# First stage of a vision tower on one core: gate and hidden products as float16 parts, in another order of steps

**Profile.** The page is one execution under the profiler, slowest core; times in us unless marked ns, Lnnn a source line. Parts: engine busy times, 40 slices in busy tenths (PEclk is TensorE's granted clock), DMA queues, the critical chain, the costliest instruction groups (busy, mean ns, idle before and its releaser), DMA issues.

```text
span 872.2 us, 23224 instructions
## 1 busy us (share of the span) xinstructions
PE 815.9 (94%) x9479; PEld 646.6 (74%) x9504; DVE 691.0 (79%) x2398; ACT 323.5 (37%) x549; POOL 434.5 (50%) x247
## 2 busy tenths in 40 slices
PE   7989999989999988948999999999999999999878
PEld 5747778747778856636887887877878878778767
DVE  1767672757674579999999999999999999999980
ACT  0343221343222144424074263452650743534530
POOL 0112221213222135766686677658665856676671
PEclk9999999999999999968999999999999999999989
DMA  9900006700001050000000000000000000000000
GB/s 342 425 36 0 19 37 269 313 1 0 18 36 56 1 206 13 3 2 15 25 3 15 27 13 10 20 14 26 3 15 26 9 8 27 13 15 3 14 15 13
DMA packets 14259, 45.86 MB, mean 53 GB/s; under 512 B 1872, under 2 KB 10704, under 8 KB 12624
## 3 DMA queue, kind: packets, MB, share of 16 engines
q1 hardware_dynamic: 13152, 44.05, 13.2%
q10 hardware_dynamic: 1008, 0.42, 0.2%
HBM read 33.19 MB, written 11.27 MB: 51 GB/s over the span
## 4 chain that ended last, share of the span: by engine, by line
PE 74%; DVE 15%; issue 8%; ACT 1%; POOL 1%; another core or an unknown queue 1%; DVEq 0%; POOLq 0%; ACTq 0%
PE ps L963 20%; PE ps L844 15%; PE ps L792 11%; PE ps L810 7%; PE ps L950 7%; PE ps L921 7%; DVE top_i L1245 3%; DVE arena L1328 2%; PE ps L771 2%; DVE top_v L1238 2%; PE ps L873 2%; PE ps L755 1%; DVE arena L1240 1%; DVE arena L1342 1%; PE ps L831 1%
## 5 line engine op out<-in xcount | busy, mean ns | idle before, releaser
L844 PE MATMUL ps<-arena 128*128 128x256 f16 x1728 | 200.4, 275 | 2.1 <-ACT arena L653 1.3
L963 PE MATMUL ps<-arena 128*128 128x256 f16 x1728 | 201.0, 275 | 1.5 <-DVE arena L1351 1.5
L963 PEld LDWEIGHTS ps<-arena 128*128 128x128 f16 x1728 | 167.3, 99 | 31.1 <-issue 10.6
L844 PEld LDWEIGHTS ps<-arena 128*128 128x128 f16 x1728 | 168.0, 99 | 29.6 <-issue 6.5
L543 POOL TENSOR_TENSOR arena<-arena 128x512 f16<-128x512 f32 x96 | 131.0, 1402 | 80.0 <-ACT arena L662 80.0
L528 POOL TENSOR_TENSOR exps<-row_exp,exps_in 128x56 f32<-128x56 f32 x18 | 166.9, 9274 | 1.4
L653 ACT ACTIVATE arena<-ps,act_scale 128x512 f32<-128x512 f32 x144 | 98.7, 686 | 81.4 <-PE ps L844 79.8
L792 PE MATMUL ps<-arena 128*128 128x384 f32 x336 | 111.4, 487 | 4.4 <-ACT arena L596 4.4
L471 POOL TENSOR_TENSOR rstd<-var_eps,neg_half 128x3 f32<-128x3 f32 x24 | 20.5, 854 | 184.6 <-DVE var_eps L1071 184.6
L662 ACT ACTIVATE arena<-arena 128x512 f16<-128x512 f32 x96 | 68.6, 777 | 84.7 <-DVE arena L1342 83.9
L792 PEld LDWEIGHTS ps<-arena 128*128 128x128 f32 x336 | 62.6, 190 | 47.1 <-ACT arena L596 6.8
(11 more groups left out here) (141 smaller groups left out, 956.0 us busy)
## 6 DMA issues: line engine op xcount, KB each, us to landing
arena<-in_patches SPq DMA_DIRECT2D x4, 1152.0 KB, 13.4
arena<-in_up SPq DMA_DIRECT2D x1, 4096.0 KB, 28.0
up_parts_dram<-arena SPq DMA_DIRECT2D x1, 4096.0 KB, 12.0
arena<-in_down SPq DMA_DIRECT2D x1, 4096.0 KB, 12.8
arena<-up_parts_dram SPq DMA_DIRECT2D x1, 4096.0 KB, 12.2
arena<-in_patches SPq DMA_DIRECT2D x6, 384.0 KB, 15.1
resid_dram<-arena SPq DMA_DIRECT2D x6, 384.0 KB, 2.3
feat_dram<-arena SPq DMA_DIRECT2D x6, 384.0 KB, 2.8
```

The source lines that it names most:

```text
L844: ins = nc.tensor.matmul(ps[:, q % 2, b * GT:(b + 1) * GT], down_parts[:, 2 * q + b, w, c * EA:(c + 1) * EA], parts[:, x, c * GT:(c + 1) * ...
L963: ins = nc.tensor.matmul(ps[:, 7, r * DIM:(r + 1) * DIM], act_parts[:, par, b, r * P:(r + 1) * P, x], up_parts[:, b, w, :], start=(b == 0 ...
```

**Starting point.**

| what | before |
|---|---|
| median of 3 runs | 872.96 us |
| the profiled execution | 873.96 us |
| its span | 872.2 us |
| TensorE products busy | 815.9 us (94%) |
| VectorE busy | 691.0 us (79%) |
| GpSimd busy | 434.5 us (50%) |
| ScalarE busy | 323.5 us (37%) |
| chain that ended last | TensorE 74%, VectorE 15%, issue 8% |

**Task.**

```python
h = patches(x) @ tok_W.T + tok_b + pos            # (64, 36, 768) -> (64, 36, 256)
n = layernorm(h)
# attention part: a gated scan over the 36 tokens of each image
y = layernorm(n) * g1 + b1
a, b, c = sigmoid(y @ Wa + ba), tanh(y @ Wb + bb), sigmoid(y @ Wc + bc)
state = a * state + (1 - a) * b                   # step by step over the tokens, from 0
n = n + c * state
z = layernorm(n) * g2 + b2
h = h + n + gelu(z @ W1 + bm1) @ W2 + bm2         # hidden size 1024
# product-key experts on layernorm(h): batch-normed queries, top 8 of 64 x 64 keys in 8 heads,
# down rows, gelu, softmax weights, up rows
h = h + experts(layernorm(h))
```

**Patch.** The gate weights and the first hidden weights are scaled by powers of two and written as two float16 parts each, once, at the start. The normalised columns of each block are scaled into one wide float32 buffer, copied to a first float16 part on ScalarE, and their remainder is made on VectorE. Each output is then six float16 products (first by first, first by second, second by first, for two chunks) instead of two float32 ones. The second block has a set of gates of its own. The orders `STEPS` and `ROW_STEPS` change, and four turnings are put inside other steps (`INSIDE`). The table maximum moves from the second scan's block to the first M step, the table groups from 3, 5, 0 to 0, 6, 2 behind the M steps. GpSimd's residual bases move behind the last of the C steps. The loop over the two halves is written out on GpSimd, ScalarE, TensorE and VectorE.

```diff
-STEPS = [("Y", 0), ("Y", 1), ("tG", 0), ("Y", 2), ("tG", 1), ("G", 0), ("tG", 2), ("G", 1), ("C", 0),
-         ("G", 2), ("tM", 0), ("C", 1), ("Ma", 0), ("tM", 1), ("Mb", 0), ("T", 0), ("C", 2), ("Ma", 1), ("tM", 2),
-         ("Mb", 1), ("tF", 0), ("Ma", 2), ("S", 0), ("Mb", 2), ("R", 0), ("tF", 1), ("R", 1), ("tF", 2),
-         ("R", 2)]
-
-ROW_STEPS = [("Y", 0), ("Y", 1), ("Y", 2), ("G", 0), ("G", 1), ("C", 0), ("G", 2), ("C", 1), ("C", 2),
+STEPS = [("Y", 0), ("Y", 1), ("Y", 2), ("tG", 0), ("tG", 1), ("G", 0), ("G", 1), ("tG", 2), ("C", 0), ("G", 2),
+         ("tM", 0), ("Ma", 0), ("C", 1), ("Mb", 0), ("C", 2), ("tM", 1), ("Ma", 1), ("tM", 2), ("Mb", 1), ("tF", 0),
+         ("T", 0), ("Ma", 2), ("S", 0), ("Mb", 2), ("R", 0), ("tF", 1), ("R", 1), ("tF", 2), ("R", 2)]
+
+INSIDE = {("tG", 0): ("Y", 2, 1), ("C", 1): ("Ma", 0, 4), ("C", 2): ("Mb", 0, 1), ("tM", 1): ("Mb", 0, 2)}
+
+ROW_STEPS = [("Y", 0), ("Y", 1), ("Y", 2), ("G", 0), ("C", 0), ("G", 1), ("G", 2), ("C", 1), ("C", 2),
              ("M", 0), ("M", 1), ("M", 2)]
...
+COL_PRODUCTS = [(x, v, c) for x, v in ((0, 0), (0, 1), (1, 0)) for c in range(DC)]
...
-        w_gate = carve(DC, 3, DIM)
-        w_mlp1 = carve(DC, HID)
+        w_gate = carve(2, DC, 3 * DIM, dt=F16)
+        w_mlp1 = carve(2, DC, HID, dt=F16)
...
-        cols = carve(2, DC, BLK)
+        cols = carve(2, 2, DC * BLK, dt=F16)
...
+        gates_2 = hidden.rearrange("p a b -> p (a b)")[:, 0:3 * DC * BLK] \
+            .rearrange("p (g e n) -> p g e n", g=3, e=DC)
+        gate_set = [gates, gates_2, gates]
+        raw_w, part_w = [raw_gate, raw_mlp1], [w_gate, w_mlp1]
...
+            sp.dma_start(raw_gate, t["w_gate"].rearrange("p c g n -> p c (g n)")).then_inc(s_gatew, 16)
             sp.dma_start(patches[:, 1], t["patches"][1]).then_inc(s_patch[1], 16)
-            sp.dma_start(w_gate, t["w_gate"]).then_inc(s_gatew, 16)
+            sp.dma_start(raw_mlp1, t["w_mlp1"]).then_inc(s_mlp1, 16)
             sp.dma_start(patches[:, 2], t["patches"][2]).then_inc(s_patch[2], 16)
-            sp.dma_start(w_mlp1, t["w_mlp1"]).then_inc(s_mlpw, 16)
             sp.dma_start(w_mlp2, t["w_mlp2"]).then_inc(s_mlpw, 16)
             sp.dma_start(table_in, t["up"]).then_inc(s_tab, 16)
-            sp.dma_start(w_q, t["w_q"]).then_inc(s_qw, 16)
...
+                def base(k):
+
+                    pool.wait_ge(s_h2, hf * BPH + BPH)
+                    a = resid[:, k]
+                    pool.tensor_tensor(a, a, embed[:, k], ALU.add).then_inc(s_pool, 1)
+                    pool.wait_ge(s_pool, hf * BPH + k + 1 + chain[0])
+                    pool.tensor_tensor(a, a, mlp_bias.unsqueeze(1).to_broadcast([P, BT, DIM]), ALU.add) \
+                        .then_inc(s_base, 1)
+
...
+            def scale_weights(m, c):
+
+                act.wait_ge(s_wscale, m + 1)
+                nc.scalar.activation(raw_w[m][:, c, :], raw_w[m][:, c, :], ACT.Identity,
+                                     scale=w_sc[:, m, c:c + 1]).then_inc(s_wwide, 1)
+
+            def first_weights(m, c):
+
+                act.wait_ge(s_wwide, 2 * m + c + 1)
+                nc.scalar.activation(part_w[m][:, 0, c, :], raw_w[m][:, c, :], ACT.Copy).then_inc(s_whi, 1)
+
+            for c in range(DC):
+                scale_weights(0, c)
+                first_weights(0, c)
...
-            with act.Fori(0, HALVES) as hf:
+            for hf in range(HALVES):
...
+                        if hf * COLS_USES + n:
+                            act.wait_ge(s_collo, hf * COLS_USES + n)
                         for c in range(DC):
-                            ins = nc.scalar.activation(cols[:, n % 2, c, :], col_slot(c), ACT.Identity,
-                                                       bias=col_par[:, g + 1, c:c + 1],
-                                                       scale=col_par[:, g, c:c + 1])
+                            ins = nc.scalar.activation(col_wide[:, c * BLK:(c + 1) * BLK], col_slot(c), ACT.Identity,
+                                                       bias=col_sc[:, g + 1, c:c + 1],
+                                                       scale=col_sc[:, g, c:c + 1])
                         ins.then_inc(s_colsb, 1)
+                        act.wait_ge(s_colsb, hf * COLS_USES + n + 1)
+                        nc.scalar.activation(cols[:, n % 2, 0, :], col_wide, ACT.Copy).then_inc(s_colhi, 1)
                     elif kind == "G":
...
+                        if k != 1:
+                            act.wait_ge(s_state, hf * BPH + (1 if k == 0 else 2))
...
-                            nc.scalar.activation(gates[:, g, e, :], out_slot(OUT_USE[kind, k] + n),
+                            nc.scalar.activation(gate_set[k][:, g, e, :], out_slot(OUT_USE[kind, k] + n),
                                                  ACT.Tanh if g == 1 else ACT.Sigmoid,
-                                                 bias=gate_bias[:, g, e:e + 1]).then_inc(s_outf, 1)
...
                     elif kind == "Ma":
+                        if k == 0:
+                            act.wait_ge(s_state, hf * BPH + 3)
...
-                                                 bias=hid_bias[:, n:n + 1]).then_inc(s_outf, 1)
+                                                 bias=hid_bias[:, n:n + 1],
+                                                 scale=w_out[:, 1:2]).then_inc(s_outf, 1)
...
+                def inside(*place):
+
+                    for (kind, k), where in INSIDE.items():
+                        if where == place:
+                            if kind == "C":
+                                turn_back(k)
+                            else:
+                                turn(normed, kind, k, s_hn if kind == "tG" else s_h2)
...
+                    if (kind, k) in INSIDE:
+                        continue
...
-                            for c in range(DC):
-                                w = w_gate[:, c, n // DC, (n % DC) * P:(n % DC + 1) * P] if kind == "G" \
-                                    else w_mlp1[:, c, n * P:(n + 1) * P]
-                                ins = nc.tensor.matmul(out_slot(OUT_USE[kind, k] + n), w, cols[:, n_c % 2, c, :],
-                                                       start=(c == 0), stop=(c == DC - 1))
+                            for m, (x, v, c) in enumerate(COL_PRODUCTS):
+                                if n == 0 and x and not c:
+                                    pe.wait_ge(s_collo, hf * COLS_USES + n_c + 1)
+                                ins = nc.tensor.matmul(out_slot(OUT_USE[kind, k] + n), w[:, v, c, n * P:(n + 1) * P],
+                                                       cols[:, n_c % 2, x, c * BLK:(c + 1) * BLK],
+                                                       start=(m == 0), stop=(m == len(COL_PRODUCTS) - 1))
                             ins.then_inc(s_out, 1)
...
+            def weight_scale(m):
...
+                dve.wait_ge(s_wall, m + 1)
+                one = slice(m, m + 1)
...
+                V.tensor_scalar(w_out[:, one], w_pow[:, one], 2.0 ** -14, None, ALU.mult)
+                link(V.tensor_scalar(w_up[:, one], w_inv[:, one], 2.0 ** 13, None, ALU.mult))
+                V.tensor_scalar(w_sc[:, m, :], col_down[:, m, :], w_up[:, one], None, ALU.mult).then_inc(s_wscale, 1)
...
+
+            def weight_rests(m, c):
+
+                dve.wait_ge(s_whi, 2 * m + c + 1)
+                V.tensor_tensor(part_w[m][:, 1, c, :], raw_w[m][:, c, :], part_w[m][:, 0, c, :], ALU.subtract) \
+                    .then_inc(s_wlo, 1)
+
+            def mlp_row(c):
+
+                dve.wait_ge(s_mlp1, 16)
+                link(weight_row(1, c))
...
+                def norm(src, dst, ready, meanwhile=None):
...
+                    if meanwhile is not None:
+                        meanwhile()
                     dve.wait_ge(s_rstd, hf * (4 * BPH) + n_var[0])
...
+                def col_rests(kind, k):
+
+                    n = COLS_USE[kind, k]
+                    dve.wait_ge(s_colhi, hf * COLS_USES + n + 1)
+                    V.tensor_tensor(cols[:, n % 2, 1, :], col_wide, cols[:, n % 2, 0, :], ALU.subtract) \
+                        .then_inc(s_collo, 1)
...
                             V.tensor_tensor(embed[:, k, j, :], row_slot(j), tok_bias, ALU.add).then_inc(s_rowf, 1)
+                        first = hf == 0 and k == 0
+                        if first:
+                            weight_scale(0)
                         dve.wait_ge(s_rowf, (hf * ROW_USES + ROW_USE[kind, k] + 2) * BT)
-                        norm(embed[:, k], resid[:, k], None)
-                        norm(resid[:, k], normed[:, k], s_hn)
+                        norm(embed[:, k], resid[:, k], None, (lambda: mlp_row(0), lambda: weight_rests(0, 1),
+                                                              lambda: mlp_row(1))[k] if hf == 0 else None)
+                        if k:
+                            norm(resid[:, k], normed[:, k], s_hn, lambda: col_rests("tG", k - 1))
```

(115 more changed lines are left out.)

111 lines of the change are left out of this document (65 added, 46 removed).

**Predicted.** TensorE was taken to bound the first stage, busy for 305 of 320 us. From 873 us, 27 us saved and 12 us added (11 us of waits, 1 us for table groups) gave 858 us, range 844 to 869.

**Outcome.** New time over old: 0.9954, so close to no change.

The changed kernel takes 868.22 us (median of 5 runs, 867.73 to 871.25) against 873.44 us in the same comparison. The ratio is 0.9954, 95% interval 0.9943 to 0.9964. The gain is 5.2 us by the medians and 4.0 us by the ratio; the forecast was 15 us.

A forecast was written before the change was run, and what follows sets the result against it.

The forecast's parts named there:

- The saving on TensorE: Gate and hidden outputs: six float16 products replace two float32 ones, 0.32 us less on each of 84 outputs, 27 us.
- The preparation of the weights: At the start: some 10 us of weight scaling, mostly under the patch products.
- The new waits: TensorE waits 2 or 3 us at the second gates and ahead of two or three hidden blocks, 11 us in all.
- The end of the stage: Behind the last normalisation: the two table groups that now stand there add 1 us.
- The strongest way to the other side: First stage: VectorE's order sets the pace, 33 us of new waits outweigh the 27, 879 us; slower 0.09.

**Why the prediction was wrong.**

The direction was right, the size was not. 858 us were forecast, 15 us less than before; 5.2 us came. That 868.2 us lies inside the range of 844 to 869, just below its upper end, is owed to the width of the range and not to the sum.

**The main cause of the outcome.** Float16 parts shorten TensorE's gate and hidden products from 111.4 to 87.3 us, and about 19 of these 24.1 us are given back. A kernel with only the float16 products, in the new order, without scaling, maxima, separate copies of the columns or remainders, took 855.8 us, 18.1 us below the kernel before. The changed kernel is 5.2 us below it. So the work that makes the parts, which lies on ScalarE and VectorE, costs 12.9 us, though neither engine is the busiest. The new order costs 2.7 us (875.85 us with float32 products against 873.13), and the remaining 3.3 us weren't collected even without the work on the parts. Together that is 18.9 us.

The trace of each kernel gives TensorE's busy and idle time from the end of the second patch block to the first use of the columns' mean:

| kernel | stretch, us | busy, us | idle, us |
|---|---|---|---|
| before | 246.5 | 237.6 | 8.9 |
| new order, float32 products | 250.0 | 237.9 | 12.0 |
| new order, only the float16 products | 229.7 | 213.5 | 16.3 |
| the changed kernel | 241.3 | 215.6 | 25.7 |
| changed, without scaling, maxima and second parts of the weights | 238.3 | 216.2 | 22.2 |
| changed, without the remainders of the columns | 240.8 | 218.2 | 22.6 |

TensorE's busy time fell by 22.0 us where the forecast had 27, and its idle time grew by 16.8 us where the forecast had 12. That is where the 9.8 us went that are missing from the gain.

**The saving on TensorE.** It was put at 27 us, by scaling a float16 product with 256 columns from 0.112 us to 0.168 us. At the full clock this was right: 24 products with 384 columns took 4.06 us, 0.169 us each. Over all of them it was 87.3 / 504 = 0.173 us, and the saving 24.1 us; 2.4 of the 2.9 us between the two are the low clock of one block, which is told below.

**The preparation of the weights.** The prediction put it mostly under the patch products, at no cost. This is the step that failed most. Without the scaling, the maxima and the second parts the kernel took 862.4 us, 10.7 us below the kernel before, so they cost 5.5 us. They delay VectorE's sums of the second patch block, for which TensorE waits 2.68 us instead of 0.99, and the last remainder stands behind a scan, so that TensorE waits 4.46 us at the first hidden block instead of 2.97. The first half of the stage went from 115.4 to 115.0 us only, and took 110.6 us without this work.

**The new waits.** They were put at 11 us, some 5 us a half. Counted from the end of the second patch block, TensorE's idle time grew by 9.5 us in the first half and by 7.3 us in the second, 16.8 us against the forecast 12 with the end of the stage. The waits of the preparation are among them. Of the places that were named, the first hidden block was right. The second gates were not: TensorE ran through them without a wait, and waited 1.26 us inside the first gates. At the third hidden block a wait of 1.15 us came as forecast behind the 8.7 us table maximum, through a row bank: the sum that frees the bank stands behind the maximum and a remainder in VectorE's order (the three end at 109.3, 110.2 and 111.2 us in the first half, and TensorE goes on at 111.35 us). With the twelve remainders taken off VectorE the kernel took 865.4 us, a gain of 2.5 us for 12 us of work; its trace has 3.1 us less idle time and 2.6 us more busy time of TensorE, most of it by the low clock. The rest of the 12.9 us, 4.9 us, belongs to ScalarE's first-part copies and to how the parts act together; no run takes the copies alone away. In the one run that left them out, with the other work, TensorE's wait inside the first gates is 0.39 us; it is 1.26 us in the changed kernel and stayed so without the preparation and without the remainders. In that place ScalarE scales two columns (0.67 us each), copies them (0.84 us) and loads a table (1.28 us) before its first gate. The Trainium skill, "ScalarE activation tables: per-element evaluation and per-set limits", section "What a function is on this engine", puts a switch between sets at 1283 ns; the trace agrees with 1.28 us.

**The clock.** The prediction had none of this. TensorE was busy for 1.1 us of the 5 us from 61 to 66 us; then the first 24 hidden products took 6.50 us at a mean granted clock of 0.61, between the levels of 1.2 and 2.4 GHz, against 4.06 us at 2.4 GHz. That is 2.4 us in the changed kernel's trace. It follows such waits without being bound to one: after 2.24 us the clock stayed full in the changed kernel's second half, and at the same place it averaged 0.72 after 2.40 us without the preparation and 0.70 after 2.24 us without the remainders. Without the remainders it came at three blocks and cost some 6 us (4.34 us for the patch products that take 2.83 us, 6.90 and 5.74 us for 24 hidden ones). So differences of a few microseconds between these kernels hold a part that is the clock's, and one trace of each can't say how large it is in the other executions. The Trainium skill, "TensorE: Matmul & The Clock Gate", section "What's actually happening", says that a clock gate with two levels follows TensorE's recent activity; these rows agree.

**The end of the stage.** The two table groups behind the last normalisation were put at 1 us. The way from the last second product to the use of the mean took 9.1 us before, 11.0 us with the new order alone and 12.1 us with the whole change, 3.0 us more. The trace shows both groups on the chain. A run without them came out 0.7 to 2 us better with an interval that touches, so their share is read from the trace and not shown by a run.

**The strongest way to the other side** was that VectorE's whole order would set the pace, at 879 us. It did not. Undoing one part, the late place of GpSimd's residual sums, took 4.7 us of waiting and blocking out of VectorE's chain in each half, and the kernel still became slower, 872.2 us, as the sums then ran beside the scans ahead of the first hidden block. TensorE's idle time grew by 2.5 us by that, and its busy time by 3.4 us at the low clock.

**What to carry to other kernels.**

When work moves off the bound engine, count the links between its last input and its first product as well as the engines' shares: here 12.9 us of a 24.1 us saving went to copies, remainders and scaling on engines that were 40% and 83% busy over the whole span. New waits can cost twice, once as idle time and once more as products at the low clock behind them; read the granted clock of both kernels before a difference of a few microseconds is put down to the edit. Work that is done once at the start is hidden only if what the bound engine needs next isn't queued behind it on the same engine. Where VectorE and GpSimd both work on SBUF, choose which VectorE instruction a GpSimd pass may fall beside; it is worth microseconds on the critical link and nothing elsewhere.

**What the runs showed of the hardware that was not expected.**

GpSimd's passes over 128x768 held up some of VectorE's instructions for the whole length of the pass. Three normalising instructions took 4.11 us instead of 1.06 us, as GpSimd's third base ran from 220.88 to 224.58 us; the timelines of VectorE and GpSimd in the changed kernel:

```profile
217.43 1.08 DVE L1233 BATCH_NORM_STATS2 stats<-arena 128x6 f32<-128x256 f32 x3
...
220.94 4.11 DVE L1245 TENSOR_SCALAR arena<-arena,mv,rstd 128x256 f32<-128x256 f32 x3 [0.97 <-POOL rstd L520]
```

```profile
216.24 1.81 POOL L543 TENSOR_TENSOR arena<-arena 128x768 f32<-128x768 f32 x1
218.13 1.81 POOL L545 TENSOR_TENSOR arena<-arena 128x768 f32<-128x768 f32 x1
...
220.88 1.81 POOL L543 TENSOR_TENSOR arena<-arena 128x768 f32<-128x768 f32 x1
222.77 1.81 POOL L545 TENSOR_TENSOR arena<-arena 128x768 f32<-128x768 f32 x1
```

The statistics at 217.43 us, with one input, ran beside GpSimd at their usual 1.08 us. With GpSimd's sums put back behind each step, two scans took 4.70 us instead of 1.93 us beside them, and in the kernel without the last table groups a tensor_scalar on 128x2 took 2.77 us instead of 0.17 us while GpSimd only wrote zeros. The Trainium skill, "SBUF — State Buffer", section "Who interferes with whom", says that the two engines share a port pair, that against a VectorE instruction in a two-port mode the first to issue holds it for its whole instruction, that a VectorE instruction with two SBUF inputs contends with GpSimd's reads and not with its writes, and one with a single input outside the two-port modes not at all. The four observations agree with that.
